# Moving the final waits for the output scatters from GpSimd to SyncE

## What was changed

The loop of three waits is deleted at the end of GpSimd's program and put, word for word, at the end of SyncE's. In SyncE's it stands behind the last weight load. The counts are 96 for each of the three semaphores (six scatters of 16 each), and the semaphores are also waited for by VectorE in `finish`, which is unchanged.

```diff
@@ SyncE's program @@
                         sp.wait_ge(gathered_in[EARLY], 16)
                     load_up_weights(n)
+            for i in range(Y_RING):
+                sp.wait_ge(y_out[i], 16 * ((SLOTS - 1 - i) // Y_RING + 1))
 
 
         @block.gpsimd
@@ GpSimd's program @@
                 scatter(s)
                 if s + GATHERED < SLOTS:
                     gather(s + GATHERED)
-            for i in range(Y_RING):
-                pool.wait_ge(y_out[i], 16 * ((SLOTS - 1 - i) // Y_RING + 1))
```

## The program it belongs to

```python
def reference(x, ctx, ...):      # x: 16 x 128 x 256, float32
    # cross attention, 16 heads of 16, over ctx of the same shape
    x = x + xattn(layernorm(x), ctx, ctx)
    # mixture of experts: each token goes to the expert with the highest score
    y = layernorm(x)
    expert = argmax(y @ wr + br)               # 8 experts
    h = gelu(y @ w1[expert] + b1[expert])      # 256 -> 1024
    return x + h @ w2[expert] + b2[expert]     # 1024 -> 256
```

## Where the time went without the edit

| | us |
|---|---|
| median of 3 runs | 311.25 (308.89 to 312.98) |
| profiled execution, its time | 310.98 |
| profiled execution, its span | 309.3 |
| TensorE busy | 287.8 (93%) |
| VectorE busy | 179.3 (58%) |
| GpSimd busy | 149.0 (48%) |
| ScalarE busy | 138.3 (45%) |

### Profiler output for the unedited kernel

One profiled execution on the slowest core, in us unless ns is written; L12 is line 12 of the kernel. 1 busy time (PEld: TensorE's weight loads), 2 busy tenths in 40 slices (PEclk: granted clock), 3 DMA queues, 4 the chain that ended last, 5 costly groups with the idle time before them and its releaser, 6 DMA issues.

```text
span 309.3 us, 8461 instructions
## 1 busy us (share of the span) xinstructions
PE 287.8 (93%) x3019; PEld 219.6 (71%) x3019; DVE 179.3 (58%) x417; ACT 138.3 (45%) x299; POOL 149.0 (48%) x402
## 2 busy tenths in 40 slices
PE   7799999999999999987789799999999999999990
PEld 6687788887777877765778589558588554475870
DVE  2648787788877788887739220453371355561900
ACT  2555666555555556652353107144544244335230
POOL 5888667767776675686444651222222211111111
PEclk9999999999999999999999989999999999999998
DMA  6994554544450000065134899788599687874000
GB/s 167 324 345 143 174 166 133 159 126 147 146 164 28 35 36 36 36 221 189 70 95 175 299 294 413 296 296 286 187 380 371 214 285 280 291 282 156 6 21 16
DMA packets 29962, 57.88 MB, mean 187 GB/s; under 512 B 2909, under 2 KB 18399, under 8 KB 29792
## 3 DMA queue, kind: packets, MB, share of 16 engines
q1 hardware_dynamic: 26624, 50.34, 46.7%
q0 software_dynamic: 2304, 6.82, 6.9%
q10 hardware_dynamic: 992, 0.17, 0.4%
HBM read 51.04 MB, written 6.55 MB: 186 GB/s over the span
## 4 chain that ended last, share of the span: by engine, by line
PE 75%; DVE 13%; POOL 5%; DMA 3%; issue 2%; ACT 1%; POOLq 0%; DVEq 0%; ACTq 0%
PE scores_all L1377 10%; PE scores_all L1374 9%; PE bank L1335 7%; PE scores_all L1347 6%; PE scores_all L1186 5%; PE scores_all L1104 5%; PE bank L1207 5%; DVE shared L751 4%; PE bank L1147 4%; PE bank L1214 4%; PE bank L1123 4%; PE bank L1347 3%; PE scores_all L1335 2%; DVE peaks L743 2%; PE bank L1137 2%
## 5 line engine op out<-in xcount | busy, mean ns | idle before, releaser
L481 POOL DMA_INDIRECT out<-y_sb,scatter_i x18 | 18.1, 1006 | 96.1 <-DVE y_sb L1055 95.5
L1377 PE MATMUL scores_all<-w_sb,hT 128*128 x160 | 37.8, 391 | 0.7 <-issue 0.7
L743 DVE TENSOR_REDUCE peaks<-scores_all 128x16 f32<-128x2048 f32 x16 | 36.7, 2291 | 0.3
L571 ACT ACTIVATE shared<-scores_all 128x2048 f32<-128x2048 f32 x16 | 30.0, 1878 | 14.6 <-PE scores_all L1186 14.6
L1377 PEld LDWEIGHTS scores_all<-w_sb,hT 128*128 128x128 f32 x160 | 30.6, 196 | 5.7 <-issue 1.8
L553 ACT ACTIVATE shared<-bank,bk_pair,own 128x128 f32<-128x128 f32 x64 | 24.1, 457 | 14.1 <-PE bank L1147 14.1
L628 ACT ACTIVATE hT<-hT 128x512 f32<-128x512 f32 x16 | 10.1, 630 | 43.7 <-DVE hT L1033 43.4
L1055 DVE TENSOR_TENSOR y_sb<-inputs,scores_all 128x256 f32<-128x256 f32 x18 | 7.6, 420 | 31.0 <-issue 23.3
L487 POOL DMA_INDIRECT inputs<-records,gather_i x18 | 17.9, 993 | 9.5 <-issue 4.9
L1186 PEld LDWEIGHTS scores_all<-shared 32*128 32x128 f32 x512 | 15.9, 186 | 8.1 <-DVE shared L751 8.1
L1186 PE MATMUL scores_all<-shared 32*128 32x128 f32 x512 | 19.0, 284 | 2.1 <-DVE shared L751 0.6
(11 more groups left out here) (239 smaller groups left out, 654.0 us busy)
## 6 DMA issues: line engine op xcount, KB each, us to landing
w_own<-in_w SPq DMA_DIRECT2D x18, 1024.0 KB, 6.5
shared<-in_w SPq DMA_DIRECT2D x12, 1024.0 KB, 7.4
w_sb<-in_w SPq DMA_DIRECT2D x8, 1024.0 KB, 5.9
records<-record SPq DMA_DIRECT2D x16, 256.0 KB, 2.3
inputs<-in_x SPq DMA_DIRECT2D x3, 512.0 KB, 7.7
inputs<-in_ctxT SPq DMA_DIRECT2D x3, 512.0 KB, 7.6
b_sb<-in_b SPq DMA_DIRECT2D x1, 1024.0 KB, 9.6
inputs<-records,gather_i POOLq DMA_INDIRECT x18, 4.5
```

Source lines behind the costliest of these rows:

```text
L481: g.indirect_dma_start(out=out[:, :], out_offset=bass.IndirectOffsetOnAxis(ap=scatter_i[:, ORDER[s]:ORDER[s] + 1], axis=0), in_=y_sb[:, s ...
L571: ins = a.activation(probsT.rearrange("p j h k -> p (j h k)"), scores_all[:], ACT.Exp, scale=SCALE)
L743: ins = v.tensor_reduce(spots, scores_all[:].rearrange("p (j c i k) -> p j c i k", j=STRIPS, c=KC, k=P), AX_X, ALU.max)
L1377: ins = t.matmul(Y_BANK[s % 2][:, 0:D], hT[:, s % 2, c], w2_flat[:, bass.ds(e * (FC * D) + c * D, D)], start=(c == 0), stop=(c == FC - 1))
```

## A guess before measuring

Path to the last scatter taken as unchanged, only the tail after its landing able to shrink: 303.35 + 2.4 + 3.0 instead of 3.5 gives a span of 308.8 us, a time of 310.7 us from 311.25 us; range 308.8 to 312.4 us.

## Timing with the edit

Run time went down by 0.57%.

The kernel with the waits on SyncE took 308.19 us (median of 22 runs, 306.72 to 311.01), the kernel before beside it 309.69 us (22 runs, 308.70 to 312.98). The ratio is 0.9943, with a 95% interval of 0.9921 to 0.9965: faster by 0.6%, 1.5 us between the two medians and about 1.8 us by the ratio. The three runs that stood ahead of the prediction had a median of 311.25 us; in 22 runs that median is 1.56 us lower.

The account below looks back on a forecast made before the run.

Parts of the forecast that it names:

- where the change acts: Up to the last scatter nothing changes; only the 3.5 to 4 us between its landing and the end can shrink.
- the mechanism, named as a condition: After the last scatter: any closing work of GpSimd's own now runs during the 1 to 2 us transfer, not after it.
- the size of that term: Gain in the tail behind the landing: 0.5 us off as likeliest, 3.0 us left instead of 3.5.
- the level of the range: Whole kernel time: 308.8 to 312.4 us around 310.7 us, starting from 311.25 us.
- The way to a slower time: At the closing: SyncE comes late and wakes slower, or the end still waits for GpSimd's queue; adds about 0.5 us, 311.8 us.

## Looking back

### Why the prediction was wrong

Below, the tail is the stretch from the start of VectorE's last add to the end of the span, and a ratio is the time of a kernel divided by that of the kernel before, with its 95% interval.

**The main cause.** The closing of the block puts a DRAIN on GpSimd, an instruction of its queue, and it takes 3.007 us in this kernel. With the waits at the end of GpSimd's program it could begin only after the last scatter had landed, at 306.0 us of a span of 309.3 us. With the waits on SyncE it runs from the end of the last scatter instruction and overlaps the flight of the data: it ends 3.01 us behind that instruction, at 306.16 us of 306.4 us. What is gained is the time from the end of the scatter instruction to the start of the old DRAIN: 306.0 - (303.35 + 0.98) = 1.7 us, the same as the two tails show (7.2 and 5.5 us), and 0.54% of 309.69 us. The measured ratio was 0.9943 (0.9921 to 0.9965), which fits.

**That this is the cause was shown four ways.** With the waits on both engines nothing was gained (1.0009, 0.9970 to 1.0049; tail 7.2 us). With the waits on ScalarE in place of SyncE the gain was the same (0.9947, 0.9911 to 0.9983; tail 5.5 us). With the old waits, but the block closed without that DRAIN, the tail fell by 3.0 us, to 4.15 us (ratio 0.9928, 0.9881 to 0.9974). With the old waits and a DRAIN put ahead of them, the tail was 5.8 us and the ratio 0.9943 (0.9901 to 0.9985).

**Right: where the change acts.** The prediction found that nothing moves up to the last scatter and that only the 3.5 to 4 us between landing and end can shrink. The scatter comes 1.28 us behind the start of the last add in both traces.

**Right: the mechanism, named as a condition.** It said that if GpSimd had closing work of its own, this would now run during the transfer, and that the gain would then be at most about the smaller of the two, the closing work and the 1 to 2 us of the transfer. This was so: 3.0 us of closing work against about 1.7 us from the end of the scatter instruction to the start of the closing work, of which the smaller counts.

**Wrong: the size of that term.** The prediction took 0.5 us off for it, with no row behind the figure, and left 3.0 us between the landing and the end. The gain in the traces was 1.7 us, and from SyncE's leaving its waits to the end there were only 1.8 us (306.4 - 304.6). The length of the closing work could have been read: the trace of before has it as an instruction on GpSimd's queue at the line of the block's closing, a DRAIN of 3,007 ns that begins at 306.0 us. It stands neither in the busy time nor in the chain that ended last, since instructions of this kind aren't counted as busy; the chain simply stopped at the end of the scatter instruction, 5 us before the span's end. With 3.0 us for the closing work, the bound "the smaller of the two" would have given the other one: 1.4 us to the landing by the prediction's own rows (303.35 + 2.4 - 304.33), and 1.7 us to the start of the DRAIN.

**Wrong: the level of the range.** It was set around a time worked out from the median of three runs, 311.25 us; 22 runs of the same kernel had 309.69 us. The predicted 310.7 us lie 2.5 us above the measured 308.19 us: 1.6 us from that start, and 0.95 us from the gain, which was 1.5 us between the medians and not 0.55 us. The low end of the range, 308.8 us, missed by 0.6 us. One of the two errors alone wouldn't have left the range: the predicted gain from 309.69 us gives about 309.1 us, and the measured gain from 311.25 us about 309.75 us.

**The way to a slower time** had two parts. That SyncE wakes more slowly and adds 0.5 us did not come to pass: with the waits on both, both engines left them at 307.0 us, and behind the DRAIN the closing semaphores of all engines took about 0.25 us, before and after. That the end waits for GpSimd's queue all the same did come true, since GpSimd's DRAIN still ends last; it adds nothing, because that DRAIN now begins during the transfer.

**The spans of the two profiled executions** differ by 2.9 us, of which only 1.7 us are the change. The other 1.2 us arose at 178 to 183 us, where a stretch at half clock in the execution of before made one group of 16 matmuls take 5.04 us in place of 3.72 us.

### What to carry to other kernels

In this kernel the engine with 3 us of closing work was also the one that waited for the last data. Either the final waits go to an idle engine (1.7 us off the tail), or the closing work goes ahead of them (1.4 us). Where the chain that ended last stops some us before the span's end, look at the queue's own instructions at the closing line, for they are not counted as busy. Where GpSimd has issued many indirect DMAs, a DRAIN placed in a stretch where it idles anyway can take most of their price off the end: with one behind the scatter of slot 15 of 0 to 17 this kernel took 0.9898 of the time before (0.9861 to 0.9935), and the waits had not been moved. The idle stretch has to be long enough: placed behind the last gather, while VectorE and transfers were at work, such a DRAIN took 3.9 us, not 2.3 us.

### What the runs showed of the hardware

At the end of the program, with the compute engines idle, GpSimd's DRAIN cost about 82 ns for each indirect DMA that GpSimd had issued since its last DRAIN, plus 43 ns: 43 ns with none, 220 ns with 2, 710 ns with 8 and 3,007 ns with all 36, or (3007 - 43)/36 = 82 ns, (710 - 43)/8 = 83 ns and (220 - 43)/2 = 88 ns. A DRAIN behind 34 of them, in the middle of the slots with VectorE nearly idle, took 2.9 us, as this rate gives. One behind 28 of them took 3.9 us, where the rate gives 2.3 us; there VectorE was busy for 2.9 us of the 3.9 us and the DMA engines for 0.82 of the time, and what made it longer stays open. At the end of the program it made no difference whether the last scatter's data had landed (3,007 ns begun after the landing) or were still in flight (3.01 us behind the scatter instruction). What a DRAIN does for each DMA isn't shown by the trace; nor is it shown that the DMAs are what is counted, and not something that grows with them, since all the rates come from this kernel's gathers and scatters. The Trainium skill, page "DMA: Bandwidth & Descriptors", section "SWDGE vs HWDGE vs iDMA", says that DMAs issued from GpSimd have their descriptors computed in software on its cores; that there is a price for each DMA on GpSimd is in keeping with it, but no run here shows the link.

The Trainium skill, page "VectorE: DVE Perf Modes", section "The DRAIN you can't avoid", tells of DRAINs that are boilerplate on all five engines, at a constant of about 12 ns, and places them in what the runtime puts before and after a kernel. Whether the DRAINs at the closing of this block are of that kind isn't shown. SyncE's, with nothing left to wait for, took 7 ns in the kernel after, but GpSimd's took 3,007 ns in the kernel before, 1% of the span; the page's constant would not have given it.
